# Low half of the attention exponentials: formed by TensorE in the score bank instead of by GpSimd and VectorE in SBUF

### What does this kernel compute?

```python
x = x + wkv(layernorm(x), ctx)                      # a scan over positions
x = x + moe(layernorm(x))                           # 16 experts, top 6, and a shared one
# third step: q = layernorm(x), k = v = ctx; 16 batches x 8 heads, ch = 16, T = S = 256
attn = einsum('bct,bcs->bts', qh * ch**-0.5, kh * ch**-0.5)
attn = softmax(attn, axis=-1)
out  = einsum('bts,bcs->bct', attn, vh)
x = x + out
x = x + ball(layernorm(x) @ W * scale)              # a projection with a norm bound
```

### Which lines change?

The exponential is written back into its score bank in f32. ScalarE copies the bank to `pr_hi` (f16) as before. TensorE then adds minus the high half to the bank, by a matmul of a negated f16 identity with `pr_hi` that accumulates, and ScalarE copies what is left to `pr_lo`. GpSimd and VectorE have no part in it any more, and the buffers `pr` go. A bank is free for the next score once `pr_lo` is copied. Where the next exponential of the same batch uses the same bank, subtraction and low copy come ahead of it in the queues of their engines, otherwise behind it. Two steps that set up the stacked keys `ks` come one slot later.

```diff
--- before.py
+++ after.py
@@ -121,18 +121,6 @@
         parts.append(cuts)
         landed.append(16 * had[r % 3])
     return parts, landed
-
-
-def low_parts(k):
-
-
-    first = 8 * FIRST_LAST
-    late = max(0, k - first) // 2
-    return k - late, late
-
-
-def low_on_vector(k):
-    return low_parts(k + 1)[1] > low_parts(k)[1]
 
 
 def bank_uses():
@@ -276,7 +264,7 @@
         v_lo = [sb(f"v_lo{i}", [P, HALF, HEADS, CH + 1], F16) for i in range(2)]
         mx = [sb(f"mx{i}", [P, HALF, HEADS]) for i in range(2)]
         shift = sb("shift", [HEADS, FEAT], F32R)
-        pr = [sb(f"pr{i}", [P, 2 * FEAT]) for i in range(2)]
+        neg_eye = sb("neg_eye", [P, P], F16)
         pr_hi = [sb(f"pr_hi{i}", [P, 2 * FEAT], F16) for i in range(4)]
         pr_lo = [sb(f"pr_lo{i}", [P, 2 * FEAT], F16) for i in range(3)]
         rsum = sb("rsum", [P, HALF * HEADS])
@@ -297,6 +285,10 @@
         score_ps += [gate_ps, up_ps]
         av_ps, misc_ps = bank("av_ps"), bank("misc_ps")
         av = av_ps[:, 0:HALF * HEADS * (CH + 1)].rearrange("p (g c) -> p g c", c=CH + 1)
+
+        def same_bank_next(m, e):
+
+            return e < 7 and score_bank[("exp", m, e)] == score_bank[("exp", m, e + 1)]
 
         def turn_bank(n, h):
 
@@ -338,10 +330,11 @@
         route_out = sem("route_out")
         route_in = [sem(f"route_in{i}") for i in range(3)]
         max_read = sem("max_read")
-        exp_read = sem("exp_read")
+        exp_set = sem("exp_set")
         pr_hi_ready = sem("pr_hi_ready")
         pr_lo_ready = sem("pr_lo_ready")
-        pr_lo_late = sem("pr_lo_late")
+        pr_rest = sem("pr_rest")
+        neg_eye_set = sem("neg_eye_set")
         v_hi_ready = sem("v_hi_ready")
         att_ready = sem("att_ready")
         up_ready = sem("up_ready")
@@ -551,13 +544,6 @@
                                                       vb[m % 2][:, st, :].rearrange("p (h c) -> p h c", h=HEADS),
                                                       v_hi[m % 2][:, st, :, 0:CH], ALU.subtract)
                     ins.then_inc(v_ready, 1)
-                if plan["exps"] + 1 <= a < plan["exps"] + 9 and not low_on_vector(8 * m + a - plan["exps"] - 1):
-                    e = a - plan["exps"] - 1
-                    pool.wait_ge(pr_hi_ready, 8 * m + e + 1)
-                    if 8 * m + e >= 3:
-                        pool.wait_ge(av_done, 8 * m + e - 2)
-                    nc.gpsimd.tensor_tensor(pr_lo[(8 * m + e) % 3][:, :], pr[e % 2][:, :], pr_hi[e % 4][:, :],
-                                            ALU.subtract).then_inc(pr_lo_ready, 1)
                 if a == plan["att_turn"] + 1:
                     norm_scale(var4_ready, m + 1, rstd4[:, :], ve4[:, :], 1, rstd4_ready)
                 if a == plan["ffn"] + 2:
@@ -635,6 +621,14 @@
                     act.wait_ge(w13_lo_ready, j + 1)
                     nc.scalar.activation(w2_hi[:, j, :], stage[j % 3][:, 2 * FEAT:3 * FEAT], ACT.Copy).then_inc(w2_hi_ready, 1)
 
+            def low_part(m, e):
+
+                act.wait_ge(pr_rest, 8 * m + e + 1)
+                if 8 * m + e >= 3:
+                    act.wait_ge(av_done, 8 * m + e - 2)
+                nc.scalar.activation(pr_lo[(8 * m + e) % 3][:, :], score_ps[score_bank[("exp", m, e)]][:, :],
+                                     ACT.Copy).then_inc(pr_lo_ready, 1)
+
             def attention(m, a):
                 plan = attn_plan(m)
                 i = qk_buffer(m)
@@ -643,7 +637,7 @@
                     if m >= 1:
                         act.wait_ge(q_out[qk_buffer(m - 1)], 32 * qk_uses(m - 1))
                     nc.scalar.activation(q_hi[:, :], q[:, :], ACT.Copy).then_inc(q_hi_ready, 1)
-                if a == 2:
+                if a == 3:
                     act.wait_ge(kraw_in, 16 * (m + 1))
                     if qk_before(m) is not None:
                         act.wait_ge(score_written, score_no[("exp", qk_before(m), 7)])
@@ -655,20 +649,20 @@
                     if m >= 1:
                         act.wait_ge(shift_out, 16 * m)
                     nc.scalar.activation(shift[:, :], misc_ps[0:HEADS, 0:FEAT], ACT.Copy, scale=-1.0).then_inc(misc_read, 1)
+                if plan["exps"] + 1 <= a < plan["exps"] + 9 and same_bank_next(m, a - plan["exps"] - 1):
+                    low_part(m, a - plan["exps"] - 1)
                 if plan["exps"] <= a < plan["exps"] + 8:
                     e = a - plan["exps"]
                     no = score_no[("exp", m, e)]
                     act.wait_ge(score_written, no)
-                    if 8 * m + e >= 2:
-                        act.wait_ge(pr_lo_ready, low_parts(8 * m + e - 1)[0])
-                        if low_parts(8 * m + e - 1)[1]:
-                            act.wait_ge(pr_lo_late, low_parts(8 * m + e - 1)[1])
-                    nc.scalar.activation(pr[e % 2][:, :], score_ps[score_bank[("exp", m, e)]][:, :], ACT.Exp,
-                                         scale=1.0 / CH).then_inc(exp_read, 1)
-                    act.wait_ge(exp_read, 8 * m + e + 1)
+                    scores = score_ps[score_bank[("exp", m, e)]][:, :]
+                    nc.scalar.activation(scores, scores, ACT.Exp, scale=1.0 / CH).then_inc(exp_set, 1)
+                    act.wait_ge(exp_set, 8 * m + e + 1)
                     if 8 * m + e >= 4:
                         act.wait_ge(av_done, 8 * m + e - 3)
-                    nc.scalar.activation(pr_hi[e % 4][:, :], pr[e % 2][:, :], ACT.Copy).then_inc(pr_hi_ready, 1)
+                    nc.scalar.activation(pr_hi[e % 4][:, :], scores, ACT.Copy).then_inc(pr_hi_ready, 1)
+                if plan["exps"] + 1 <= a < plan["exps"] + 9 and not same_bank_next(m, a - plan["exps"] - 1):
+                    low_part(m, a - plan["exps"] - 1)
                 if a == plan["v_split"]:
                     act.wait_ge(vb_in[m % 2], 16 * (m // 2 + 1))
                     if m >= 2:
@@ -717,6 +711,7 @@
 
             act.wait_ge(early_in, 16 * N_EARLY)
             nc.scalar.activation(gw_hi[:, :, :], gw[:, :, :], ACT.Copy, scale=W_SCALE).then_inc(gate_w_hi, 1)
+            nc.scalar.activation(neg_eye[:, :], eye_sb[:, :], ACT.Copy, scale=-1.0).then_inc(neg_eye_set, 1)
             for slot in range(FIRST_SLOT, LAST_SLOT + 1):
                 moe_first = slot % 3 in MOE_FIRST["act"]
                 if moe_first:
@@ -810,7 +805,7 @@
                     if m >= 1:
                         dve.wait_ge(q_out[qk_buffer(m - 1)], 32 * qk_uses(m - 1))
                     nc.vector.tensor_scalar(q[:, :], xb, mv3[:, 0:1], rstd3[:, 0:1], ALU.subtract, ALU.mult).then_inc(q_ready, 1)
-                if a == 3:
+                if a == 4:
                     dve.wait_ge(ks_hi_ready, m + 1)
                     low = ks[qk_buffer(m)][64:STACK, :, :]
                     nc.vector.tensor_tensor(low, kraw[64:STACK, :, :], low.bitcast(F32), ALU.subtract).then_inc(ks_ready, 1)
@@ -822,12 +817,6 @@
                     dst = mx[m % 2][:, tt, :].rearrange("q (a p) -> q a p", a=2)[:, :, p]
                     nc.vector.tensor_reduce(dst, score_ps[score_bank[("max", m, v)]][:, :].rearrange("q (a k) -> q a k", a=2), AX_X,
                                             ALU.max).then_inc(max_read, 1)
-                if plan["exps"] + 1 <= a < plan["exps"] + 9 and low_on_vector(8 * m + a - plan["exps"] - 1):
-                    e = a - plan["exps"] - 1
-                    dve.wait_ge(pr_hi_ready, 8 * m + e + 1)
-                    dve.wait_ge(av_done, 8 * m + e - 2)
-                    nc.vector.tensor_tensor(pr_lo[(8 * m + e) % 3][:, :], pr[e % 2][:, :], pr_hi[e % 4][:, :],
-                                            ALU.subtract).then_inc(pr_lo_late, 1)
                 if a == plan["values_out"]:
 
                     dve.wait_ge(av_done, 8 * (m + 1))
@@ -1009,7 +998,7 @@
 
                 if score_before[key] is not None:
                     kind, m, u = score_before[key]
-                    pe.wait_ge(max_read if kind == "max" else exp_read, 8 * m + u + 1)
+                    pe.wait_ge(max_read if kind == "max" else pr_lo_ready, 8 * m + u + 1)
                 elif score_bank[key] >= 2:
                     pe.wait_ge(h_ready, TILES * BLOCKS)
 
@@ -1066,6 +1055,12 @@
                             ins = nc.tensor.transpose(y_ps[bb // 2][:, col:col + P], ysb[:, c, bb * P:(bb + 1) * P], eye_sb[:, :])
                     ins.then_inc(y_turned, 1)
 
+            def take_high(m, e):
+
+                pe.wait_ge(pr_hi_ready, 8 * m + e + 1)
+                nc.tensor.matmul(score_ps[score_bank[("exp", m, e)]][:, :], neg_eye[:, :], pr_hi[e % 4][:, :], start=False,
+                                 stop=True, skip_group_check=True).then_inc(pr_rest, 1)
+
             def attention(m, a):
                 plan = attn_plan(m)
                 i = qk_buffer(m)
@@ -1075,6 +1070,7 @@
                     if v == 0:
                         if m == 0:
                             pe.wait_ge(consts_set, N_SET)
```

(7 more changed lines are left out.)

### Where does the old version spend its time?

One profiled execution on the slowest core, in us unless ns is written; L12 is line 12 of the kernel. 1 busy time (PEld: TensorE's weight loads), 2 busy tenths in 40 slices (PEclk: granted clock), 3 DMA queues, 4 the chain that ended last, 5 costly groups with the idle time before them and its releaser, 6 DMA issues. The chain is left out here.

```text
span 799.5 us, 12399 instructions
## 1 busy us (share of the span) xinstructions
PE 610.8 (76%) x4120; PEld 329.8 (41%) x4120; DVE 646.8 (81%) x1265; ACT 358.6 (45%) x676; POOL 376.8 (47%) x388
## 2 busy tenths in 40 slices
PE   0057758699968868998868788998899998557873
PEld 0023323244434434554434444554445554345642
DVE  6975898966799899878799999877767778677774
ACT  2044434333334544554245454563264654425771
POOL 4023445332355745755265664563265755433441
PEclk9999999999999999999999999999999999755555
DMA  4025624220632303012522312003322230123100
GB/s 135 0 98 154 185 70 127 80 67 3 185 87 72 100 15 92 16 34 62 171 74 60 94 30 78 28 22 91 102 88 89 80 105 9 44 83 94 36 15 14
DMA packets 45663, 59.75 MB, mean 75 GB/s; under 512 B 6368, under 2 KB 29408, under 8 KB 45600
## 3 DMA queue, kind: packets, MB, share of 16 engines
q1 hardware_dynamic: 45600, 58.96, 24.4%
HBM read 52.38 MB, written 6.55 MB: 74 GB/s over the span
## 5 line engine op out<-in xcount | busy, mean ns | idle before, releaser
L527 POOL TENSOR_TENSOR h_lo<-hb,h_hi 128x512 f16<-128x512 f32 x100 | 119.9, 1199 | 191.7 <-ACT h_hi L619 191.5
L559 POOL TENSOR_TENSOR pr_lo<-pr,pr_hi 128x512 f16<-128x512 f32 x112 | 135.1, 1216 | 23.3 <-ACT pr_hi L671 23.2
L619 ACT ACTIVATE h_hi<-hb 128x512 f16<-128x512 f32 x100 | 62.6, 626 | 151.7 <-DVE hb L772 138.8
L1022 PE MATMUL up_ps<-xT_hi,w_hi 128*128 128x512 f16 x200 | 78.7, 393 | 32.4 <-DVE hb L772 29.9
L666 ACT ACTIVATE pr<-score_ps 128x512 f32<-128x512 f32 x128 | 75.8, 592 | 54.7 <-PE score_ps L1099 30.4
L758 DVE SCALAR_TENSOR_TENSOR th<-th,gate_ps 128x512 f32<-128x512 f32 x100 | 68.2, 682 | 37.1 <-ACT th L614 36.5
L1022 PE MATMUL gate_ps<-xT_hi,w_hi 128*128 128x512 f16 x200 | 78.3, 392 | 23.4 <-DVE th L758 23.4
L671 ACT ACTIVATE pr_hi<-pr 128x512 f16<-128x512 f32 x128 | 80.7, 630 | 4.1
L1035 PE MATMUL y_ps<-h_hi,w_hi 128*128 128x512 f16 x200 | 77.5, 387 | 6.5 <-DVE res L787 6.5
L823 DVE TENSOR_REDUCE mx<-score_ps 128x2 f32<-128x512 f32 x96 | 65.7, 688 | 15.8 <-PE score_ps L1084 15.3
L1022 PE MATMUL gate_ps<-xT_lo,w_hi 128*128 128x512 f16 x200 | 78.3, 392 | 0.0
(11 more groups left out here) (179 smaller groups left out, 1329.8 us busy)
## 6 DMA issues: line engine op xcount, KB each, us to landing
arena<-experts SPq DMA_DIRECT2D x25, 384.0 KB, 4.0
cb<-c_scratch SPq DMA_DIRECT2D x32, 256.0 KB, 3.5
arena<-ctx_heads SPq DMA_DIRECT2D x16, 384.0 KB, 4.1
qz<-q_scratch SPq DMA_DIRECT2D x84, 64.0 KB, 2.3
cb<-c_scratch SPq DMA_DIRECT2D x16, 224.0 KB, 2.9
cb<-c_scratch SPq DMA_DIRECT2D x16, 192.0 KB, 2.8
cb<-c_scratch SPq DMA_DIRECT2D x16, 160.0 KB, 2.7
res<-x SPq DMA_DIRECT2D x4, 512.0 KB, 5.3
```

What stands on the lines that cost most here:

```text
L527: nc.gpsimd.tensor_tensor(h_lo[t % (LAG + 1)][:, :], hb[t % 2][:, :], h_hi[t % (LAG + 1)][:, :], ALU.subtract).then_inc(h_lo_ready, 1)
L559: nc.gpsimd.tensor_tensor(pr_lo[(8 * m + e) % 3][:, :], pr[e % 2][:, :], pr_hi[e % 4][:, :], ALU.subtract).then_inc(pr_lo_ready, 1)
L1022: ins = nc.tensor.matmul(bank_ap, wt[:, j, gu, k, :], xt[i][:, k, :], start=(k == 0 and wt is w13_hi and xt is xT_hi), stop=last)
```

### How fast was the old version?

| | |
|---|---|
| time, median of 2 runs | 800.36 us (799.49 to 801.22) |
| span of the profiled execution | 799.5 us |
| PE busy | 610.8 us (76%) |
| DVE busy | 646.8 us (81%) |
| ACT busy | 358.6 us (45%) |
| POOL busy | 376.8 us (47%) |
| granted TensorE clock, in tenths, 40 slices | 9999999999999999999999999999999999755555 |
| chain that ended last, by engine | DVE 13%; PE 12%; issue 10%; POOL 8%; ACT 4%; DMA 1% |
| its largest line | POOL pr_lo L559 5% |

### What was predicted before the run?

TensorE and VectorE were taken to share the bound, with latency chains setting the pace in the last 99 us. Costs of 38, 15 and 21 us sum to 74, less some 18 given back: net +56, 856 us, range 822 to 892.

### Did it help?

Run time went up by 11.1%.

| | before | changed |
|---|---|---|
| time, median | 800.36 us | 890.89 us (888.51 to 893.28) |
| span of the profiled execution | 799.5 us | 886.7 us |
| ratio, 95% interval | | 1.1115 (1.1072 to 1.1159) |

A forecast was written before the change was run, and what follows sets the result against it.

The forecast's parts named there:

- slower by over 2%: Whole kernel: the outcome given chance 0.87, against 0.08 for within 2% and 0.05 for faster by over 2%.
- The loss named as likeliest: Whole kernel: 74 us of costs less some 18 us given back, net +56 us, giving 856 us.
- The same-bank stop: Where a maximum falls between two exponentials, 54 times: TensorE stops some 1.1 us each, 59 us, 38 after hiding.
- 42 others: Among the expert tiles, where banks alternate: a loop of some 2.4 us against about 2 us, 0.35 each, 15 us.
- a third hidden by VectorE: At the 54 same-bank stops: VectorE's share of the bound hides a third of 59 us, leaving 38.
- The 18 us given back: GpSimd's queue before the experts' low halves, ScalarE's waits for it and 16 VectorE subtractions: some 18 us returned.
- 21 us were forecast: Last four batches: the loop replaces a pace of about 1.4 us, up to 1.0 us for each of 32, a third hidden.
- The prediction's way to the other side: GpSimd's removed 135 us lay on the end chain and VectorE hides TensorE's stops entirely: about 780 us.

### Why was the prediction right in its way and too small in its sum?

The main cause of the 90.5 us (800.4 to 890.9) is the score bank. Before, ScalarE's exponential freed it; with the change it stays taken through exponential, high half, subtraction and low copy, and the next score stands in TensorE's in-order queue until it is free. The old kernel with only a later release, once GpSimd's low half is done, took 918.1 us; with only the added work, and the old release, it took 827.9 us. And the changed kernel with two more banks for the last four batches' exponentials, all work unchanged, took 871.3 us.

**The mechanism was the one forecast.** The prediction said that the bank stays taken until the low half is copied, that TensorE stops where the next score needs the same bank, and that this makes the kernel slower by over 2%. That held. The loss named as likeliest was 56 us (856 us); 90.5 came, and the time lies only 1 us inside the range of 822 to 892. The sum was too small by 34.5 us, so that the range held is in part luck.

**The same-bank stop was given one price for all, and the third block paid more than double.** Forecast were 38 us for 54 scores that need the same bank, 0.70 us each, and 15 us for 42 others, 53 in all (1.1 us for each stop, less a third hidden by VectorE; 59 less a third is 39, which changes nothing). Measured were 17.1, 11.5 and 28.6 us in the three attention blocks there, 57.2 in all. The gross sum was near, but it lay elsewhere. By the forecast's prices the first two blocks (42 of the 54 stops, 22 of the others) should have lost 37 us and lost 28.6; the third (12 stops, 20 others) should have lost 16 and lost 28.6. Within a batch, the step from exponential to exponential grew where the same bank is needed by 0.61 and 0.59 us in the first two blocks, and by 1.87 in the third, above even the full 1.1. Where banks alternate it grew by 0.23, 0.28 and 0.40 us, against 0.35 forecast.

**That VectorE hides a third of the stops was read from one stretch and used for all.** The stretch read had VectorE busy 66 of 70 us. In the first two blocks the steps took 3.0 us before the change, and the loop through the bank stretched them to some 3.6. In the third block VectorE was busy only 99.4 of 135.1 us before the change, a step took 2.15 us, and the loop added 1.3 us in nine steps of twelve (2.16 to 3.46).

**One waiter was left out.** In three steps of the third block a matmul of the maxima, ahead of the subtraction in TensorE's queue, also had to wait for a bank whose low copy wasn't made: such waits are 5.9 us in that block, and the three steps took 5.7 us on average where they had taken 2.1. The forecast had only scores of exponentials wait.

**The 18 us given back can't be found.** GpSimd's busy time fell from 376.8 to 241.4 us and VectorE's from 646.8 to 600.9, and ScalarE's waits for GpSimd's low halves (21.4 us before) are gone. But its waits for the score rose from 30.4 to 73.8 us and new ones of 38.3 us for the subtraction came. In the third block GpSimd's busy time fell from 71.7 to 32.4 us while the block took 28.6 us more. The steps between exponentials of a batch hold 81.8 of the 87.2 us by which the profiled execution grew, so the rest of the kernel gave back nothing on balance; no run takes GpSimd's work away alone. That GpSimd's subtraction was the largest line of the chain that ended last (5%) showed that it was passed through, not that time would vanish with it: what replaced it took its place in the chain, with the low copy's 5%.

**The last four batches cost more than forecast.** 21 us were forecast, 1.0 us for each of 32 exponentials (a loop of 2.4 us in place of a pace of 1.4) with a third hidden; 29.4 us were measured. The loop was right, 2.58 us in steady steps. On average the steps grew from 1.51 to 2.37 us, 0.86 each and 24.1 in all, so about a seventh of the forecast 1.0 us was hidden and not a third; 5.3 us more came outside these steps. Of the 29.4 us, 19.7 hang on the banks: they went with four banks in place of two, with a rise of the granted clock from 0.52 to 0.60 that came along. With the low copy ahead of the next high half and nothing else changed, 11.4 us came back there, so a good part of the bank's wait was made by the place of one copy in ScalarE's queue. The added work alone costs 13.1 us in this stretch. These numbers come from different kernels and overlap; they don't have to add up.

**What stood against the forecast did not come.** The prediction's way to the other side, 780 us, asked that GpSimd's time lie on the end chain and that VectorE hide TensorE's stops; TensorE waited 67.7 us in all for low copies in the changed kernel.

A theory formed after the result fell too: that not the length of the hold but the place of the new steps in the queues was the whole cost. A release only after GpSimd's low half, with no new step, cost 114 us against 803.9 us on the same chip, some of it by a lower granted clock (0.91 in place of 0.99 in the first block). With the subtraction moved ahead of the expert matmuls of its slot the kernel took 918.5 us, not less: TensorE stopped for the high half instead, and the low copy stood behind a tanh. Place does count where banks alternate: with the low copy ahead of the next high half the kernel took 870.8 us.

Open: how the loss among the expert tiles splits between length of hold and queue order. The kernel without the subtraction (862.0 us) points to some 10 us for half a microsecond of hold there; a changed kernel with more banks among the expert tiles was not tried, as the kernel's eight bank tensors are all in use there. The two steps that set up the stacked keys one slot later were not run alone either.

### What carries over to other kernels?

A PSUM bank is a buffer with a queue of its own: before adding a pass over scores in place, write down the loop from one matmul into a bank to the next and compare it with the spacing of its users before, stretch by stretch (here a step of about 3.5 us against 3.0 in two blocks and 2.2 in the third, where it cost most); engines at 50 to 80% busy say nothing about it. List every user of the bank, here the maxima too. Where a copy frees a bank, put it ahead of everything in its engine's queue that the next user of the bank doesn't need, and where other banks are idle, use them. Don't count on hidden or returned time from one busy stretch: read who is busy in each stretch by itself.

### What was not expected of the hardware?

ScalarE reads and writes the same bank as fast as it reads a bank and writes SBUF: the exponential in place took 584 ns, 592 before, and the f16 copy from the bank took 597 ns where that from SBUF had taken 630. And added work counts most where ScalarE's passes follow one another without a pause: the extra matmul and copy cost 13.1 us in the last stretch, with its 32 exponentials, against 12.9 us for the 96 among the expert tiles. The average step there went from 1.51 to 1.99 us.
